# Six semaphores of their own for the weight preparation inside an attention loop

**Trace summary.** How to read it: one execution, slowest core, us unless ns; L and a number is a source line. 1 busy time by engine, 2 the same in 40 slices (tenths; PEclk the granted TensorE clock), 3 DMA queues, 4 the chain that set the end, 5 groups by cost and what they waited for, 6 DMA issues and landing times.

```text
span 5958.8 us, 41979 instructions; the slowest of 8 cores (5935.3 to 5958.8 us)
## 1 busy us (share of the span) xinstructions
PE 3863.1 (65%) x14646; PEld 1259.1 (21%) x14646; DVE 1075.4 (18%) x1461; ACT 1187.0 (20%) x1425; POOL 309.8 (5%) x581
## 2 busy tenths in 40 slices
PE   4087675766756757757747757557466666666887
PEld 0032121212211211111212112123121212112333
DVE  2611112111111112221222211111111111110111
ACT  1100231321322213303313312200122222220000
POOL 0000000000000000000000000000111111110000
PEclk8588787777877878878878878778798988888898
DMA  1000110110110001101101101011200000004222
GB/s 57 14 18 8 32 39 22 36 36 23 39 28 19 4 16 44 49 20 47 53 17 53 46 20 30 32 57 48 86 31 28 31 29 31 28 34 148 101 99 101
DMA packets 85734, 246.33 MB, mean 41 GB/s; under 512 B 16990, under 2 KB 17022, under 8 KB 83606
## 3 DMA queue, kind: packets, MB, share of 16 engines
q1 hardware_dynamic: 56886, 167.82, 8.9%
q0 software_dynamic: 28640, 75.82, 3.7%
HBM read 167.79 MB, written 75.50 MB: 41 GB/s over the span
## 4 chain that ended last, share of the span: by engine, by line
PE 58%; DVE 12%; DMA 11%; ACT 10%; issue 8%; ACTq 0%; DVEq 0%; POOLq 0%; SPq 0%; POOL 0%
PE ps L766 12%; PE ps L965 5%; PE ps L967 5%; PE ps L1056 4%; PE ps L1058 4%; PE ps L734 3%; PE ps L753 3%; ACT pt L795 3%; DMA attn_scr<-pt 2%; PE ps L990 2%; PE ps L530 2%; PE ps L532 2%; PE ps L534 2%; PE ps L736 2%; PE ps L735 2%
## 5 line engine op out<-in xcount | busy, mean ns | idle before, releaser
L766 PE MATMUL ps<-pt,v_hat 128*65 128x512 f32 x2048 | 994.4, 632 | 24.1 <-DVE wtout L501 13.6
L795 ACT ACTIVATE pt<-ps,negc 128x2048 f32<-128x2048 f32 x256 | 503.6, 1967 | 996.8 <-PE ps L753 776.6
L734 PE MATMUL ps<-q_hi,k_hi 64*128 64x512 bf16 x1024 | 226.3, 435 | 443.5 <-ACT wsgn L491 224.4
L1056 PE MATMUL ps<-h_ahi,wt_dn 128*128 128x512 bf16 x1024 | 392.9, 384 | 135.8 <-DMA h_alo<-h_scr_lo 135.8
L965 PE MATMUL ps<-xn_hi,wt_up 128*128 128x512 bf16 x1024 | 456.1, 445 | 28.6 <-DMA wt_up<-wup_t_scr 25.6
L967 PE MATMUL ps<-xn_lo,wt_up 128*128 128x512 bf16 x1024 | 451.6, 441 | 0.0
L766 PEld LDWEIGHTS ps<-pt,v_hat 128*65 128x65 f32 x2048 | 277.0, 146 | 601.0 <-issue 601.0
L990 PE MATMUL ps<-h2b,ones_row 128*1 128x512 f32 x256 | 136.7, 615 | 400.9 <-ACT h2b L987 400.9
L1058 PE MATMUL ps<-h_alo,wt_dn 128*128 128x512 bf16 x1024 | 392.7, 383 | 0.0
L976 ACT ACTIVATE hful<-hpre 128x512 f32<-128x512 f32 x128 | 80.5, 629 | 817.2 <-DVE hpre L972 817.2
L736 PE MATMUL ps<-q_hi,k_lo 64*128 64x512 bf16 x1024 | 229.4, 439 | 0.0
(11 more groups left out here) (218 smaller groups left out, 3795.1 us busy)
## 6 DMA issues: line engine op xcount, KB each, us to landing
wstg<-wup_in SPq DMA_DIRECT2D x128, 256.0 KB, 2.7
wstg<-wdn_in SPq DMA_DIRECT2D x128, 256.0 KB, 2.6
h_scr_hi<-hhi POOLq DMA_DIRECT2D x128, 128.0 KB, 2.0
h_scr_lo<-hlo POOLq DMA_DIRECT2D x128, 128.0 KB, 2.0
h_ahi<-h_scr_hi SPq DMA_DIRECT2D x4, 4096.0 KB
h_alo<-h_scr_lo SPq DMA_DIRECT2D x4, 4096.0 KB
attn_scr<-pt POOLq DMA_DIRECT2D x64, 128.0 KB, 2.2
wup_t_scr<-wtout POOLq DMA_DIRECT2D x64, 128.0 KB, 2.0
```

Of the source, the lines that this page charges most:

```text
L734: out_list.append(lambda: c.inc(te.matmul(pb, kh, qh, start=True, stop=False), "sc_mm0"))
L766: c.inc(te.matmul(ps[0:65, b * 512:(b + 1) * 512], vrr[:, kc, h, 0:65], ptb[:, pcol:pcol + 512], start=(kc == 0), stop=(kc == KC - 1)), "p ...
L795: c.inc(sc.activation(ptb, ps[0:128, 0:2048], AF.Exp, bias=negc[:, 0:1]), "exp")
L1056: c.inc(te.matmul(ps[0:128, b * 512:(b + 1) * 512], wt, hh, start=(hc == 0), stop=False), "dn_mm0")
```

**Starting point.**

| what | value |
|---|---|
| time before, median of 2 runs | 6241.31 us (6159.14 to 6323.49) |
| the profiled execution's own time | 5960.43 us |
| its span on the slowest core | 5958.8 us |
| PE busy | 3863.1 us (65%) |
| ACT busy | 1187.0 us (20%) |
| DVE busy | 1075.4 us (18%) |
| chain that ended last | PE 58%, DVE 12%, DMA 11%, ACT 10%, issue 8% |
| granted PE clock, 700 to 1500 / 1500 to 2400 / 2600 to 3500 us | 0.79 / 0.80 / 0.79 |
| granted PE clock, 1500 to 1700 us | 0.83 |

**Task.**

```python
xn = layernorm(x)                                    # x: (8, 2048, 1024)
q, k, v = heads(xn @ qkv_w.T + qkv_b)                # 16 heads of 64
logits = q @ k.T / 8 - softplus(decay_alpha) * abs(i - j)
s = softmax(logits) @ v @ out_w.T + out_b

def ternary_linear(x, w):
    alpha = mean(abs(w))                             # over the whole matrix
    w_t = sign(w) * (abs(w) > 0.5 * alpha)
    return (x / (rms(x) + 1e-8)) @ w_t.T

h = gelu(ternary_linear(xn, w_up))                   # w_up: 4096 x 1024
g = silu(ternary_linear(h, w_down))                  # w_down: 1024 x 4096
return x + s * g
```

**Modification.** Six tags of the weight preparation join the set of dedicated semaphores, and SyncE gets one more wait between the two passes of `w_units`. All instructions and their order on each engine stay. A count taken for one of the other tags no longer includes the weight instructions, and a count taken for one of the six includes only its own.

```diff
 _DED = {"pv_g", "vh_ev", "s_ev", "up_ev", "dn_ev", "g_h", "h_lo", "h2_rd",
         "d_h", "d_hB", "d_wto", "d_wtoB", "d_ws", "d_wsB", "d_wt", "d_wtB",
-        "fin_o", "qn_rx", "kn_rx", "g_s", "fin_m", "con_g"}
+        "fin_o", "qn_rx", "kn_rx", "g_s", "fin_m", "con_g",
+        "ws_abs", "ws_add", "wt_abs", "wt_g", "wt_m", "w_tcp"}
@@
         w_state["stats_done"] = True
         yield
+        c.wait(sy, "ws_abs", c.val("ws_abs"))
         for (win, wtscr, thcol, npieces) in ((wup_in, wup_t_scr, 0, NPC_UP),
                                              (wdn_in, wdn_t_scr, 1, NPC_DN)):
```

**Estimate beforehand.** TensorE was taken to bound the attention stage (chain of waits 58% PE). 224 + 149 + 20 = 393 us, 6.6%, scaled to 412 us off 6241 us, gave 5830 us, lowered a little to 5790 us; range 5540 to 5930 us.

**Outcome.** Run time went down by 3.6%.

The changed kernel takes 5890.59 us (median of 11 runs, 5763.56 to 6061.93) beside 6017.19 us for the kernel before in the same comparison (10 runs). The ratio is 0.9638 with a 95% interval of 0.9576 to 0.9701. Some executions show one die at a lower granted clock; the ratio leaves them out (so it is about 216 us of 5963 us, and not the difference of the two medians), and the profiles are read on core 1, which stayed undisturbed in both. Its span went from 5956.7 us (clock 0.815) to 5766.4 us (clock 0.819): 190 us, a ratio of 0.968, inside the interval.

What follows compares the result with a forecast made beforehand.

Steps and rivals of the forecast that it cites:

- the gap of a step: Attention loop step: next scores start at 3308.22 us though the product with V starts at 3305.92; after, at about 3305.9.
- 224 us under the sign: Attention scores: TensorE's whole wait for the sign of a weight piece, 224.4 us, goes.
- 149 us under the absolute value: Attention scores: TensorE's whole wait for the absolute value of a weight piece, 148.7 us, goes.
- about 20 us go at the heads of the pairs: Pair heads: TensorE started about 2.6 us after the decay tables; that goes in each of 8 pairs, 20 us.
- the sum: Whole kernel: 224 + 149 + 20 = 393 us saved, 6.6% of the profiled 5960 us.
- The strongest way to the other side: Attention stretches: clock falls from 0.79-0.80 to 0.67, taking back all 393 us, time near 6240 us; within 2% had 0.07.
- the dense stretch: The stretch from 1500 to 1700 us, dense already, shows clock 0.83, which speaks against a lower clock.

**Why the prediction was right in direction and wrong in size.**

The main cause of the measured 0.9638: the steps of the attention loop no longer wait for weight instructions that stand in a shared count. TensorE's scores waited for the sign of a weight piece, and the product with V and the exponential waited for the ternary piece on VectorE. The four pairs of the second pass, where sign and ternary piece are made, give 149 of the 194 us that all eight pairs give back. With only the tags of the second pass on semaphores of their own the ratio was 0.9761 (0.9686 to 0.9836); with only the sign and absolute value of that pass it was 0.977 (0.9663 to 0.9878).

**That the gap of a step goes and is not replaced: right.** It was forecast that the 2.3 us of idle time in a step of the second pass go and the step takes about 5.8 us. It takes 5.7 us, with no idle time before the scores. The largest saving is there: 43.3, 40.5 and 41.3 us in the three full pairs of the second pass.

**That 224 us under the sign and 149 us under the absolute value are all weight cost: wrong, and this is the step that failed.** The prediction took two rows of the waits, found one step of 2.3 us that proved the mechanism, and added up the whole rows. But 62 waits of 224.4 us are 3.6 us each on average, and the longest was 14.9 us; the step shown does not explain them. On core 1 only 36 of the 62 lasted 1 to 3 us, 55.5 us together; 20 lasted longer, 166.5 us together, and all of these stood at the start of a query block. A query block begins with a wait for the normalization and the store of the block before, 12 to 14 us inside a pair. Weight instructions stood in the count that the scores waited for and came last, so the wait bore their name. In the changed kernel TensorE's waits at the first score matmul of a step still came to 345.3 us in 32 places, where they had been 438.5 us before (224.7 under the sign, 148.5 under the absolute value and 65.3 under the exponential, on core 1): 93 us went instead of 373. With no weight instruction in the loop at all they came to 340.2 us. With the change, and with the first exponential of blocks 1 to 3 of a pair freed from the wait for the block before, they came to 96.3 us, and the ratio was 0.9217. The first pass had little to win: these waits were 188.3 us there before and 172.1 us after, and its two tags alone brought 0.9927, where 149 us would have been 0.975.

**That about 20 us go at the heads of the pairs: right, and a little too small.** 252.5 us of waits became 224.5 us, 28 us; the copies and the scaling stayed, as forecast.

**Terms that the sum left out.** The product with V had lost 21.6 us to VectorE and ScalarE weight work (13.6 + 4.8 + 3.2), and now loses nothing. The reductions of the norms wait 13.1 us less (52.1 to 39.0). TensorE is busy 37 us less in the pairs with the same instructions. By the clock records of the two traces it worked 535.5 us of the pairs at a granted clock of 0.50 before and 474.4 us after; by estimate, taking work at half the clock to last twice as long, half of these 61 us, about 31 us, is time saved. With 93 + 28 + 22 + 13 = 156 us of the 157 us of idle time that TensorE lost in the pairs named, and 37 us of busy time, the eight pairs give back 194 us (3288.4 to 3094.3 us on core 1), against 393 us forecast.

**That the time would end near 5790 us: near the measured 5890.59 us and inside the range, but with a saving about twice too large.** The nearness is luck. The forecast took 412 us off 6241 us, the median of two runs, and then 40 us more for which it gave no reason. More runs put the time before at 6017.19 us, 224 us lower, and the measured ratio makes the saving about 216 us, 196 us less than 412: one error hid the other. The ratio forecast was 0.93, the measured 0.9638.

**The strongest way to the other side, a lower granted clock for denser matmuls: it did not come.** The clock of a full pair went from 0.79 to 0.80 in the second pass, and with the block starts freed as well it was 0.83, the value of the dense stretch that the forecast went by.

**What to carry to other kernels.**

A shared counter on an in-order engine turns "wait for this instruction" into "wait for all of that engine's work so far": give side work that is woven into a pipeline its own counter, on every engine it runs on. Read a wait row by its count and its longest wait before taking its total: when the mean is well above the one step you looked at, the row holds other waits that merely ended with the same instruction. The floor comes from the same loop without the side work: here 385.7 us for a pair (the mean of six, taken for each of the first seven) and 364.2 us for the last, 3064.1 us, which bounds the gain at about 224 us (3288.4 us before, less 3064.1); the change took 194 us of it. That floor holds for the loop as it stands: once its longest wait, at the block starts, was shortened, a pair took 354.8 to 361.4 us with the weight work in it.

**What the runs showed of the hardware.**

A pause can cost twice: its own time, and slower matmuls behind it. Windows of the changed kernel on core 1, right after the 13.63 us of idle time of a block start and some microseconds later:

```profile
2269.90:2274.00 4.10, 4.02 (x17) 0.98 (x18) 0.91 (x2) 0.98 (x2) 0.54 (x1) 0.50 0.27 79
2278.00:2284.00 6.00, 6.00 (x32) 1.72 (x30) 1.20 (x5) 2.84 (x3) 0.54 (x1) 1.00 0.23 66
```

TensorE resumes at a granted clock of 0.50 (1.2 GHz), where a row of two score matmuls takes 0.61 us, and is later at 1.00 (2.4 GHz) with 0.39 us. The Trainium skill, page "TensorE: Matmul & The Clock Gate", section "Part 1: The HAM clock gate", says that the throttled state is the default and that activity releases it; these two stretches agree, with 0.50 after the pause and 1.00 in the work that follows.

A higher mean clock need not mean faster matmuls. Freeing the block starts raised the granted clock of a pair from 0.80 to 0.83, but TensorE was busy 271.4 to 274.8 us in each of the four pairs read, beside 271.8 to 274.0 us in the same pairs without it. The mean counts idle time too: in pair 1 the time at 0.50 fell from 153.5 to 123.3 us, and TensorE's busy time within it only from 61.9 to 58.8 us.
